# Attention maxima on two row halves of the array, with three PSUM banks for maxima and two for scores

## The diff under test

The maximum pass uses only four of the six pairs of parts (hi and mid of both sides), 64 rows a head. Heads 0 and 1 of a group keep these rows on partitions 0 to 63, heads 2 and 3 on 64 to 127, and the maximum matmuls of a head of each half are issued one after the other into two different banks. Full stacks still have all six pairs and the two rows of the maximum; each stack DMA is cut in two, and so is each DMA of a row. The tables of the stacks put the pairs in another order. Where the keys of a block are 128 or 256, the causal mask is added on TensorE by an identity matmul with the mask, and one VectorE reduction takes two heads' maxima from a bank. Blocks of 512 keys below the diagonal are reduced without a mask; diagonal blocks of 384 and 512 keep the masked instruction. The maxima of the two key chunks are kept apart and joined at the end by one VectorE instruction, and the buffer of the maxima is doubled. `MAX_RING` is 3 banks instead of 2, `ST_RING` 2 instead of 3.

```diff
...
@@ -31,13 +19,17 @@
 NEG = -3.0e38
 TWO_ONES = float(np.array([0x3F803F80], np.uint32).view(np.float32)[0])
 
-Q_STACK = (0, 1, 2, 0, 1, 0)
-K_STACK = (0, 0, 0, 1, 1, 2)
-STACK = len(Q_STACK) * DK
+Q_STACK = (0, 1, 0, 1, 2, 0)
+K_STACK = (0, 0, 1, 1, 0, 2)
+HALF = 64
+
+STACK_AT = ((0, 16, 32, 48, 64, 80), (64, 80, 96, 112, 32, 48))
+SHIFT_AT = (96, 0)
+SHIFT_ROWS = 32
 RING = 3
 LAG = 2
-MAX_RING = 2
-ST_RING = 3
+MAX_RING = 3
+ST_RING = 2
 M_STEP = 9
 MARGIN = 5
 EARLY = 8
...
@@ -113,14 +105,22 @@
 
 
 
+    def pairs(n):
+
+        return [((0, 1), (2, 3))] if 2 * n <= CH else [((0,), (2,)), ((1,), (3,))]
+
     def units(r, g):
         return [("max", r, g, i, kc, m) for i in range(NT) for kc in range(i // TC + 1)
-                for m in range(QUAD) if sharing(keys(i, kc), m)]
+                for m in range(len(pairs(keys(i, kc))))]
 
     def unit_keys(unit):
 
         _, r, g, i, kc, m = unit
-        return keys(i, kc) * len(sharing(keys(i, kc), m))
+        return keys(i, kc) * sum(len(js) for js in pairs(keys(i, kc))[m])
+
+    def masked_by_matmul(i, kc):
+
+        return kc == i // TC and 2 * keys(i, kc) <= CH
 
     NU = len(units(0, 0))
 
...
@@ -336,7 +336,8 @@
 
         vaug = sb("vaug", [P, 2, NT, H * VW + DK])
         prob = sb("prob", [P, RING, QUAD, CH])
-        rmax = sb("rmax", [P, QUAD * NT])
+        rmax = sb("rmax", [P, 2, 2, QUAD, NT])
+        identb = sb("identb", [P, P], BF16)
         mrow = sb("mrow", [QUAD * NT, 2, P], BF16)
         oacc = sb("oacc", [P, CH])
         rden = sb("rden", [P, NC, TC, QUAD])
...
@@ -399,8 +402,8 @@
 
         scratch = nc.dram_tensor("parts_scratch", [2, 2, P, 3, S], BF16, kind="Internal").ap()
 
-        STACK_DMAS = 2 * len(Q_STACK)
-        ROWS_DMAS = 2
+        STACK_DMAS = 2 * 2 * len(Q_STACK)
+        ROWS_DMAS = 2 * 2
 
         def block(base, odd, first, count, last):
 
...
@@ -438,6 +441,10 @@
             def batch(tensor, r):
                 return tensor[base + r] if isinstance(base, int) else tensor[bass.ds(base + r, 1)][0]
 
+            def rmax_of(r, g):
+
+                return rmax[:, g % 2]
+
             def v_half(r):
 
                 return (odd + r) % 2
...
@@ -448,13 +455,26 @@
                     u = order["max", r, g, i, kc, m]
                     if (i, kc, m) == (0, 0, 0):
                         await_item(pe, stacked[g], ("stack", g, r), 16 * STACK_DMAS)
-                    if u >= MAX_RING:
-                        pe.wait_ge(max_read, u - MAX_RING + 1)
+                    if 2 * u + 2 > MAX_RING:
+                        pe.wait_ge(max_read, 2 * u + 2 - MAX_RING)
                     n = keys(i, kc)
-                    for a, j in enumerate(sharing(n, m)):
-                        mm = nc.tensor.matmul(ps_max[:, u % MAX_RING, a * n:(a + 1) * n],
-                                              qst[0:STACK, g, j, i * P:(i + 1) * P],
-                                              kst[0:STACK, g, j, kc * CH:kc * CH + n], start=True, stop=True)
+                    by_matmul = masked_by_matmul(i, kc)
+                    sides = pairs(n)[m]
+                    for a in range(len(sides[0])):
+                        for side in range(2):
+                            j, rows = sides[side][a], slice(HALF * side, HALF * side + HALF)
+                            mm = nc.tensor.matmul(ps_max[:, (2 * u + side) % MAX_RING, a * n:(a + 1) * n],
+                                                  qst[rows, g, j, i * P:(i + 1) * P],
+                                                  kst[rows, g, j, kc * CH:kc * CH + n], start=(a == 0),
+                                                  stop=not by_matmul)
+                    if by_matmul:
+                        if first and u == 0:
+                            pe.wait_ge(mask_set, 1)
+                            pe.wait_ge(identb_set, 1)
+                        tri = mask[:, S - P:S].unsqueeze(1).to_broadcast([P, 2, P])
+                        for side in range(2):
+                            bank_ = ps_max[:, (2 * u + side) % MAX_RING, 0:2 * n].rearrange("p (a n) -> p a n", n=n)
+                            mm = nc.tensor.matmul(bank_[:, :, n - P:n], identb[:, :], tri, start=False, stop=True)
                     mm.then_inc(max_full, 1)
 
                 def scores(r, s, m):
...
@@ -463,7 +483,7 @@
                     q0, n = width(k)
                     u = order["scores", r, s, m]
                     if first and u == 0:
-                        pe.wait_ge(rows_ready, 3)
+                        pe.wait_ge(rows_ready, 6)
                         pe.wait_ge(ones_set, 1)
                     if k == 0 and m == 0:
                         await_item(pe, rows_set, ("rows", r, g), 16 * ROWS_DMAS)
...
@@ -535,8 +555,9 @@
                                 mm = nc.tensor.matmul(ps[:, t * D:(t + 1) * D], src[:, kt, (t0 + t) * P:(t0 + t + 1) * P],
                                                       wt[:, kt, col:col + D], start=(kt == 0), stop=(kt == KD - 1))
                     elif what == "m":
-                        await_item(pe, max_read, units(r, *a)[-1])
-                        mm = nc.tensor.transpose(ps[0:QUAD * NT, 0:P], rmax[:, :], ident[:, :])
+                        await_item(pe, joined, ("join", r, *a))
+                        mm = nc.tensor.transpose(ps[0:QUAD * NT, 0:P], rmax_of(r, *a)[:, 0, :, :]
+                                                 .rearrange("p j i -> p (j i)"), ident[:, :])
                     elif what == "o":
                         g, c = a
                         if start:
...
@@ -690,16 +711,26 @@
                     if first and u == 0:
                         dve.wait_ge(mask_set, 1)
                     dve.wait_ge(max_full, u + 1)
-                    if kc:
-                        dve.wait_ge(max_read, u)
                     n = keys(i, kc)
-                    m0 = (NT - 1 - i) * P + kc * CH
-                    for a, j in enumerate(sharing(n, m)):
-                        scored, row = ps_max[:, u % MAX_RING, a * n:(a + 1) * n], rmax[:, j * NT + i:j * NT + i + 1]
-                        ins = nc.vector.tensor_tensor_reduce(
-                            out=scored, in0=scored, in1=mask[:, m0:m0 + n], scale=1.0, scalar=row if kc else NEG,
-                            op0=ALU.add, op1=ALU.max, accum_out=row)
-                    ins.then_inc(max_read, 1)
+                    row = rmax_of(r, g)
+                    for side, js in enumerate(pairs(n)[m]):
+                        scored = ps_max[:, (2 * u + side) % MAX_RING, 0:len(js) * n]
+                        if kc == i // TC and not masked_by_matmul(i, kc):
+                            ins = nc.vector.tensor_tensor_reduce(
+                                out=scored, in0=scored, in1=mask[:, S - n:S], scale=1.0, scalar=NEG,
+                                op0=ALU.add, op1=ALU.max, accum_out=row[:, kc, js[0], i:i + 1])
+                        else:
+                            ins = nc.vector.tensor_reduce(
+                                out=row[:, kc, js[0]:js[-1] + 1, i:i + 1],
+                                in_=scored.rearrange("p (a n) -> p a n", n=n), axis=AX.X, op=ALU.max)
+                        ins.then_inc(max_read, 1)
+
+                def join(r, g):
+
+                    row = rmax_of(r, g)
+                    dve.wait_ge(max_read, 2 * (order[units(r, g)[-1]] + 1))
+                    nc.vector.tensor_tensor(row[:, 0, :, TC:NT], row[:, 0, :, TC:NT], row[:, 1, :, TC:NT],
+                                            ALU.max).then_inc(joined, 1)
 
                 def statistics(n, r, t):
 
...
@@ -735,6 +766,8 @@
 
                 def ones():
 
+                    dve.wait_ge(ident_loaded, 16)
+                    nc.vector.tensor_copy(identb[:, :], ident[:, :]).then_inc(identb_set, 1)
                     nc.vector.memset(vaug[:, :, :, H * VW:], 0.0)
                     nc.vector.memset(vaug[:, :, :, 0:H * VW].rearrange("p u t (h e) -> p (u t) h e", e=VW)[:, :, :, DK],
                                      1.0).then_inc(ones_set, 1)
...
@@ -864,11 +899,13 @@
                         pool.wait_ge(root_done[0], NC)
 
 
-                        for n, (rows, value) in enumerate(((qst[STACK:P], 0.0), (kst[STACK:P], 0.0),
-                                                           (kst[STACK:STACK + 2], TWO_ONES))):
-                            nc.gpsimd.memset(rows.rearrange("p a b c -> p (a b c)").bitcast(F32),
-                                             value).then_inc(rows_ready, 1)
-                            pool.wait_ge(rows_ready, n + 1)
+                        n = 0
+                        for stack, count, value in ((qst, SHIFT_ROWS, 0.0), (kst, SHIFT_ROWS, 0.0), (kst, 2, TWO_ONES)):
+                            for side in range(2):
+                                rows = stack[SHIFT_AT[side]:SHIFT_AT[side] + count, :, 2 * side:2 * side + 2, :]
```

(30 more changed lines are left out.)

## The program it belongs to

```python
def attention(x):                       # x: 8 x 1024 x 256
    Q, K, V = einsum('bsm,qhkm->qbhsk', x, w_qkv)
    scores = einsum('bhsk,bhtk->bhst', Q, K) / sqrt(16)
    scores = where(causal, scores, -inf)
    attn = einsum('bhst,bhtk->bhsk', softmax(scores), V)
    return concat_heads(attn) @ w_o.T

def ffn(x):                             # 256 -> 64 -> 1024 -> 64 -> 256
    return (gelu((x @ U1) @ V1 + b1) @ U2) @ V2 + b2

x = x + layernorm(attention(layernorm(x)))
x = x + layernorm(ffn(layernorm(x)))
```

## Where the time went without the edit

| | |
|---|---|
| measured time, median of 3 runs | 1772.76 us (1764.25 to 1779.58) |
| span of the profiled execution | 1778.4 us |
| TensorE busy | 1535.0 us, 86% |
| VectorE busy | 1233.9 us, 69% |
| ScalarE busy | 962.1 us, 54% |
| GpSimd busy | 462.5 us, 26% |
| mean granted TensorE clock | 0.945 |
| from 800 to 1200 us: TensorE, VectorE, ScalarE busy | 367.66, 298.82, 239.56 us |

### Its profile

The page is one execution under the profiler, slowest core; times in us unless marked ns, Lnnn a source line. Parts: engine busy times, 40 slices in busy tenths (PEclk is TensorE's granted clock), DMA queues, the critical chain, the costliest instruction groups (busy, mean ns, idle before and its releaser), DMA issues. The chain is left out here.

```text
span 1778.4 us, 26019 instructions
## 1 busy us (share of the span) xinstructions
PE 1535.0 (86%) x8288; PEld 619.5 (35%) x8288; DVE 1233.9 (69%) x4106; ACT 962.1 (54%) x1742; POOL 462.5 (26%) x642
## 2 busy tenths in 40 slices
PE   2469897899989997899988998899998998899856
PEld 1123333333443333433443333433443334323322
DVE  6458776866797775866887765976787766857231
ACT  1015554567556564566555665476555665556632
POOL 5012221323232321322223311322223321301320
PEclk9679998999999998999999999999999999989986
DMA  2652554024330633006340632206340633100100
GB/s 68 107 104 28 89 90 84 1 57 65 88 79 1 119 84 83 3 37 84 84 84 1 105 79 71 35 6 115 84 84 1 100 77 61 27 1 13 36 1 24
DMA packets 66286, 104.94 MB, mean 59 GB/s; under 512 B 11936, under 2 KB 37152, under 8 KB 66144
## 3 DMA queue, kind: packets, MB, share of 16 engines
q1 hardware_dynamic: 66144, 103.19, 30.3%
HBM read 69.08 MB, written 33.55 MB: 58 GB/s over the span
## 5 line engine op out<-in xcount | busy, mean ns | idle before, releaser
L699 DVE CUSTOM_DVE_ANT_0 ps_max<-ps_max,mask 128x512 f32<-128x512 f32 (+3 forms) x1024 | 592.8, 608 | 235.0 <-PE ps_max L455 231.4
L600 ACT ACTIVATE prob<-ps_st 128x512 f32<-128x512 f32 (+1 forms) x1216 | 625.0, 577 | 231.8 <-PE ps_st L473 227.2
L455 PE MATMUL ps_max<-kst,qst 96*128 96x512 bf16 (+3 forms) x1536 | 459.8, 341 | 110.5 <-DVE rmax L699 91.2
L473 PE MATMUL ps_st<-qst,kst 128*128 128x512 bf16 (+3 forms) x1536 | 389.0, 335 | 35.0 <-PEq L950 22.2
L813 POOL TENSOR_SCALAR_AFFINE_SELECT prob<-prob 128x512 f32<-128x512 f32 x256 | 163.8, 641 | 702.9 <-ACT prob L600 702.5
L492 PE MATMUL ps_pv<-prob,vaug 128*32 128x512 f32 (+3 forms) x3072 | 332.6, 506 | 0.8 <-ACT prob L600 0.6
L455 PEld LDWEIGHTS ps_max<-kst,qst 96*128 96x128 bf16 x1536 | 137.1, 98 | 562.1 <-DVE rmax L699 406.1
L699 DVE CUSTOM_DVE_ANT_0 ps_max<-ps_max,mask,rmax 128x384 f32<-128x384 f32 (+3 forms) x512 | 271.0, 555 | 73.0 <-PE ps_max L455 46.1
L699 DVE DVE_READ_ACCUMULATOR2_ANT rmax<- 128x1 f32 x1536 | 215.1, 140 | 0.0
L473 PEld LDWEIGHTS ps_st<-qst,kst 128*128 128x128 bf16 x1536 | 143.3, 99 | 167.6 <-ACT prob L600 70.2
L557 PE MATMUL ps_side<-backT,v1s 64*128 64x512 f32 x256 | 150.3, 678 | 2.5 <-ACT backT L647 1.5
(11 more groups left out here) (60 smaller groups left out, 1336.4 us busy)
## 6 DMA issues: line engine op xcount, KB each, us to landing
parts_scratch<-parts SPq DMA_DIRECT2D x32, 768.0 KB, 3.9
qst<-parts_scratch SPq DMA_DIRECT2D x192, 128.0 KB, 6.7
kst<-parts_scratch SPq DMA_DIRECT2D x192, 128.0 KB, 9.5
xin<-x_dram SPq DMA_DIRECT2D x16, 512.0 KB, 8.9
xres<-x_dram SPq DMA_DIRECT2D x8, 1024.0 KB, 5.9
out_dram<-y SPq DMA_DIRECT2D x16, 512.0 KB, 3.0
qst<-mrow SPq DMA_DIRECT2D x64, 8.0 KB, 1.9
wqkv<-w_qkv_t_dram SPq DMA_DIRECT2D x1, 768.0 KB, 7.4
```

What stands on the lines that cost most here:

```text
L455: mm = nc.tensor.matmul(ps_max[:, u % MAX_RING, a * n:(a + 1) * n], qst[0:STACK, g, j, i * P:(i + 1) * P], kst[0:STACK, g, j, kc * CH:kc * ...
L473: mm = nc.tensor.matmul(ps_st[:, u % ST_RING, i * n:(i + 1) * n], kst[:, g, j, kt * P:(kt + 1) * P], qst[:, g, j, q0:q0 + n], start=True, ...
L600: nc.scalar.activation(prob[:, slot % RING, js[0]:js[-1] + 1, 0:n], ps_st[:, u % ST_RING, 0:len(js) * n].rearrange("p (j n) -> p j n", n=n ...
L699: ins = nc.vector.tensor_tensor_reduce(out=scored, in0=scored, in1=mask[:, m0:m0 + n], scale=1.0, scalar=row if kc else NEG, op0=ALU.add, ...
```

## Timing with the edit

The kernel now needs 2.7% more time.

The changed kernel takes 1819.14 us (median of 4 runs, 1816.21 to 1820.49) against 1772.84 us before: ratio 1.0266, 95% interval 1.0232 to 1.0300. It is slower by 46 us.

What follows compares the result with a forecast made beforehand. The prediction took TensorE as the bound (367.66 of 400 us busy in the steady part). It summed 1773 - 94 (TensorE work) - 80 (shorter waits) + 90 (lost score bank) to about 1690 us, range 1605 to 1780.

Steps and rivals of the forecast that it cites:

- the price of the score bank: Scores with two banks instead of three: 0.35 us more wait in each of 256 steps, 90 us added.
- 94 us off TensorE: Maximum pass on TensorE: 121 us saved by row halves, 27 given back to mask matmuls, net about 94 us.
- 121 us for the halves: Maximum pass on TensorE: 242 us of columns, of which 121 go if the two row halves run side by side.
- 27 us back for mask matmuls: On TensorE, 256 new mask matmuls of 256 columns give back 27 us of the saving.
- 80 us from shorter waits: Maximum pass: fewer, longer units let VectorE lag further before TensorE stops; waits put 80 us shorter.
- VectorE's shorter work: One VectorE instruction for two heads saves about 190 ns, 8 times in each of 32 groups, about 50 us.
- The forecast of the slower side: Halves do not overlap, 256 score steps each stall 0.6 us (154 us): about 1873 us; slower by over 1%, chance 0.18.

## Review

### Why the prediction was wrong

**The main cause.** Two things that the change adds cost more than all that it saves. First, it takes a PSUM bank from the scores and gives it to the maxima. With two score banks instead of three, and nothing else changed, the old kernel went from 1775.7 to 1853.7 us, and the new pass from 1793.9 to 1873.5 us: about 80 us. TensorE then waits for exponentials before it may write scores: before matmuls 70.1 us instead of 10.4 in the old kernel, 97.4 instead of 20.2 in the new pass. Second, the maximum pass rearranged into pairs of banks costs about 74 us before any gain of the halves. Against this stand the third maximum bank, worth about 27 us in the old pass and 54 in the new one, and the two row halves, worth 31 to 45 us. Swapping the banks in the old kernel, with no other edit, gave 1827 us, about the time of the whole change.

**One way through the change, each step measured** (medians, us, from three sessions in which the kernel before took 1772.8, 1771.4 and 1775.7, so that a difference between sessions is uncertain by some 4 us):

| step | time | difference |
|---|---|---|
| kernel before | 1776 | |
| maxima in pairs of banks, mask on VectorE, full rows | 1849 | +74 |
| mask of short blocks by matmul, reductions of two heads | 1839 | -10, not clear of noise |
| two row halves | 1794 | -45 |
| two score banks | 1874 | +80 |
| third maximum bank: the changed kernel | 1819 | -54 |

Another order gives other shares: with the final banks the halves are worth 31 us, and mask matmuls with merged reductions cost 28 us.

**Right: the price of the score bank.** The forecast put 90 us on having two score banks, from 0.35 us more wait in each of 256 steps. It is 78 and 80 us, and it is the wait that the forecast named.

**Wrong: 94 us off TensorE.** The forecast took 121 us for the halves, half of the columns at full rate, and gave 27 us back for mask matmuls. It put the change of the array's tiling at nothing. The halves do run together, two matmuls in 0.39 us where one takes 0.38. But changing the array from 128 rows to two times 64 and back costs about 0.1 us each time: 0.32 instead of 0.22 us from a score to the pair, and 0.32 us from the pair to the next score. A score and a pair cost 0.64 us; with full rows in the same kernel, 0.66. With the halves alone undone the changed kernel took 1850.6 us, so they save 31 us. Of these, 18.7 lie next to a feed-forward matmul that has 64 rows itself, beside which the maxima run without a change of tiling. The Trainium skill, page "TensorEngine Tiling (Array Packing)", section Key Properties, says that changing the tiling mode, not just the tile, drains TensorE. The intervals of 0.32 against 0.22 us agree with it. The 27 us for mask matmuls look right, but in part by luck: with the mask of the short blocks back on VectorE the changed kernel took 1791.2 us, 28 less, and that run also undid the merged reductions, so that the price of the matmuls alone was not measured. In time the two changes brought 31 - 28 = 3 us, not 94.

**Wrong: 80 us from shorter waits.** The forecast said that fewer and longer units let VectorE lag further before TensorE stops; no row stood behind the 80. The opposite holds. A unit now needs two banks at once, and with two banks in the ring the kernel lets TensorE start a unit only when VectorE has read all of the one before, so that on the maxima the engines take turns. The rearranged pass, with full rows, the old banks and the mask on VectorE, took 1849 us: TensorE waited 162.5 us for maximum banks before matmuls instead of 91.2, and VectorE 417 us for maxima instead of 277.5. The 71 us more of TensorE's wait are close to the 74 us of time. The third bank, which the forecast did not price, then gives 54 us, 27 more than it gives the old pass. Pairs and third bank together cost about 20 us, where the forecast had 80 us saved. The same page of the Trainium skill, section "Gotcha 1: PSUM Pressure", says that row tiles write to different PSUM banks and so press on PSUM; the pairs of banks here are an instance.

**Off the path: VectorE's shorter work.** The forecast counted about 50 us of shorter instructions. VectorE is in fact busy 101 us less, and the kernel is slower. Giving 40 us of work back to VectorE while taking the mask matmuls off TensorE made it 28 us faster.

**The forecast of the slower side** had the halves not overlap at all and each of 256 steps stall for a whole exponential, 154 us. The halves do overlap and the bank costs 80 us, and the kernel is slower anyway: the 80 us of shorter waits, which this side counted too, did not come.

**Not settled.** The 74 us were not split further into the wait for two banks, the coarser mixing with the scores, the join and the split transfers, so that the wait for two banks is argued from the waits and not isolated; a unit with one bank and both row halves was not tried.

### What to carry to other kernels

Count PSUM banks as a queue of each producer and consumer before moving one: try the swap alone in the old kernel, one constant each, before building what needs it. Side-by-side row tiles pay where their neighbours on TensorE have that kind of tiling already (18.7 of the 31 us here) or where many pairs follow one another (6.3 us); one pair between two full-array matmuls pays the change twice and gains next to nothing (0.64 against 0.66 us). Shorter busy time of an engine brought nothing here, where the other engine set the pace; look at what a unit must hold before it can start.

### What the runs showed of the hardware

Entering and leaving a row tiling costs about 0.1 us each (0.32 instead of 0.22 us between the starts of matmuls of 512 columns). The busy time of TensorE hides it, since the modelled end of a matmul (0.39 us after its start) covers the gap; it shows in the starts, and in weight loads that start with their matmul instead of under the one before.

Matmuls on different row halves need not start in the order of TensorE's list: a maximum of 64 rows started 0.01 us after the first of the two records of a feed-forward matmul of 64 rows, 0.52 us before the second; with full rows the maxima that follow the same matmul in the list start 0.52 us after its second record.

The reduction of 512 columns without a mask is hardly shorter than the masked one (684 against 712 ns in the changed kernel).

The stack transfers, with the same bytes cut into twice as many, land faster: a median of 2.2 to 2.3 us instead of 6.7 and 9.5, and the hardware queue's share falls from 30.3% to 19.0%. With all heads on the same partitions again and the transfers still cut it is 25.3%, with medians of 3.4 and 3.8 us, so both the cut and the spread over other partitions seem to count. Hardly anything waited for it: TensorE's one wait for stack data is 13.4 us, 16.0 before.
